# Head of a recommendation-tower kernel: the load order on two queues, and the engine that adds the table bases

## The diff under test

Three edits, all in the first few microseconds. ScalarE waits for the two memsets and runs its one warm activation first, and issues its three loads behind it. SyncE waits until the ids have landed before it issues `bias9` and `sel9`. The addition of the table bases leaves POOL, with its wait for the ids, and becomes VectorE's first instruction; POOL waits for the semaphore `rows_ready` alone.

```diff
         def _(sp):
             sp.dma_start(index_parts[:, :], t["index_parts"]).then_inc(l_ids, 16)
             sp.dma_start(proj_w[:, :], t["proj_w"]).then_inc(l_proj, 16)
+            sp.wait_ge(l_ids, 16)
             sp.dma_start(bias9[:, 0:E], t["bs"].partition_broadcast(P)).then_inc(l_nine, 16)
             sp.dma_start(sel9[:, :, :], t["sel9"]).then_inc(l_nine, 16)
...
             pool.wait_ge(consts_ready, 10)
-            pool.wait_ge(l_ids, 16)
...
-            pool.tensor_tensor(rows_at[:, :, :], ids.rearrange("p (h k) -> p h k", k=HALF),
-                               bases.unsqueeze(1).to_broadcast([P, NG * TILES // HALF, HALF]),
-                               ALU.add).then_inc(rows_ready, 1)
             pool.wait_ge(rows_ready, 1)
             gather(range(STEPS))
...
         def _(act):
+            act.wait_ge(consts_ready, 2)
+            act.activation(warm[:, :], eps[:, :], ACT.Sqrt)
             act.dma_start(comb_w[:, :], t["comb_w"]).then_inc(l_comb, 16)
             act.dma_start(wdT[:, :, :], t["wdT"]).then_inc(l_dense, 16)
             act.dma_start(denseT[:, :, :], t["denseT"]).then_inc(l_dense, 16)
...
-            act.wait_ge(consts_ready, 2)
-            act.activation(warm[:, :], eps[:, :], ACT.Sqrt)
             for tick in range(START, END):
...
+            dve.wait_ge(l_ids, 16)
+            dve.tensor_tensor(rows_at[:, :, :], ids.rearrange("p (h k) -> p h k", k=HALF),
+                              bases.unsqueeze(1).to_broadcast([P, NG * TILES // HALF, HALF]),
+                              ALU.add).then_inc(rows_ready, 1)
             for tick in range(START, END):
```

## The program it belongs to

```
rows    = [tbl_f[ids[:, f]] for f in range(26)]      # 512 x 26 embedding rows of 64 floats
s       = layer_norm(rows @ Ws.T) * gs + bs          # to 128 features
y       = layer_norm over 32 of (Wsi applied over the 26 fields) * gsi + bsi
x       = layer_norm(dense @ Wd.T) * gd + bd         # dense path, 128 features
items   = concat(x, y)                               # 33 items per sample
flat    = lower triangle of items @ items.T          # 528 pair products
z       = layer_norm(flat @ Wl.T)[:, :384] * gl + bl
h1      = relu(concat(z, dense) @ W_top1 + b_top1)
h2      = relu(h1 @ W_top2 + b_top2)
out     = h2 @ W_top3                                # 512 x 1
```

## Baseline

| what | value |
|---|---|
| median of 3 runs | 181.1 us |
| all runs | 179.42, 181.12, 181.10 us |
| span of the profiled execution | 216.2 us |
| instructions in it | 3315 |
| mean granted TensorE clock in it | 0.865 |

### Its profile

How to read it: one execution, slowest core, us unless ns; L and a number is a source line. 1 busy time by engine, 2 the same in 40 slices (tenths; PEclk the granted TensorE clock), 3 DMA queues, 4 the chain that set the end, 5 groups by cost and what they waited for, 6 DMA issues and landing times.

```text
span 216.2 us, 3315 instructions
## 1 busy us (share of the span) xinstructions
PE 163.0 (75%) x1189; PEld 110.3 (51%) x1189; DVE 120.7 (56%) x325; ACT 78.7 (36%) x221; POOL 107.9 (50%) x139
## 2 busy tenths in 40 slices
PE   0373406489859698686699689789969999978985
PEld 0171303354645356444275576385649676448574
DVE  1405200997384445766665818559548689876410
ACT  2103001051546354414424234444233655463152
POOL 4777774571665646667545666656755000352000
PEclk9996555859979799969589959799997999999999
DMA  6211891010111101231001112211101011000000
GB/s 210 82 28 26 270 352 25 12 27 15 18 24 20 27 16 21 52 78 37 18 17 23 26 27 55 70 30 24 25 18 28 19 49 33 0 2 3 0 0 0
DMA packets 9730, 9.76 MB, mean 45 GB/s; under 512 B 3666, under 2 KB 7378, under 8 KB 9459
## 3 DMA queue, kind: packets, MB, share of 16 engines
q0 software_dynamic: 3328, 3.41, 8.1%
q1 hardware_dynamic: 5954, 5.18, 7.6%
q10 hardware_dynamic: 432, 0.97, 1.4%
HBM read 7.98 MB, written 0.00 MB: 37 GB/s over the span
## 4 chain that ended last, share of the span: by engine, by line
PE 45%; another core or an unknown queue 17%; DVE 16%; ACT 10%; issue 9%; DMA 2%; SPq 0%; ACTq 0%; DVEq 0%
PE pz L487 7%; PE pc L451 6%; PE pf L503 5%; PE py L472 4%; PE tu L434 4%; PE pf L529 3%; PE tu L424 3%; PE pf L522 3%; DVE y_ms L1091 3%; ACT gram L783 2%; PE py L503 2%; PE py L467 2%; DMA proj_w<-proj_w_dram 2%; PE pf L605 2%
## 5 line engine op out<-in xcount | busy, mean ns | idle before, releaser
L389 POOL DMA_INDIRECT emb<-tables_dram,rows_at x104 | 100.0, 961 | 61.2 <-PE tu L424 26.4
L487 PE MATMUL pz<-T 128*64 128x67 f32 x512 | 24.4, 242 | 9.7 <-ACT gram L783 4.0
L451 PE MATMUL pc<-wbd,emb 128*128 128x192 f32 (+4 forms) x128 | 30.0, 344 | 1.4 <-issue 1.1
L451 PEld LDWEIGHTS pc<-wbd,emb 128*128 128x128 f32 x128 | 20.7, 206 | 20.1 <-issue 17.1
L487 PEld LDWEIGHTS pz<-T 128*64 128x64 f32 x512 | 19.9, 149 | 18.4 <-issue 12.9
L1091 DVE TENSOR_REDUCE y_ms<-ysq 128x16 f32<-128x512 f32 x32 | 20.4, 679 | 12.6 <-ACT ysq L772 12.4
L757 ACT ACTIVATE embT<-tu 128x256 f32<-128x256 f32 x26 | 9.9, 380 | 43.3 <-PE tu L424 31.0
L434 PE MATMUL tu<-mbd,embT 128*128 128x128 f32 x104 | 19.2, 313 | 3.8 <-issue 2.3
L472 PE MATMUL py<-cs,wg 64*128 64x512 f32 x64 | 21.1, 746 | 0.0
L783 ACT ACTIVATE gram<-pz 128x268 f32<-128x268 f32 x32 | 12.5, 389 | 23.7 <-remote 12.6
L1100 DVE TENSOR_TENSOR T<-py,y_r 128x512 f32<-128x512 f32 x32 | 20.6, 687 | 0.6
(11 more groups left out here) (142 smaller groups left out, 208.4 us busy)
## 6 DMA issues: line engine op xcount, KB each, us to landing
emb<-tables_dram,rows_at POOLq DMA_INDIRECT x104, 2.4
z<-gram SPq DMA_DIRECT2D x48, 32.0 KB
w<-w_dram SPq DMA_DIRECT2D x1, 1280.0 KB
wl<-wl_dram SPq DMA_DIRECT2D x1, 1024.0 KB
denseT<-denseT_dram ACTq DMA_DIRECT2D x1, 512.0 KB
w<-w_dram SPq DMA_DIRECT2D x1, 512.0 KB
comb_w<-comb_w_dram ACTq DMA_DIRECT2D x1, 311.0 KB, 3.3
sel<-sel_dram SPq DMA_DIRECT2D x1, 240.0 KB
```

The source lines that it names most:

```text
L389: pool.indirect_dma_start(emb[:, 2 * pair + half, :], None, t["tables"], bass.IndirectOffsetOnAxis(ap=rows_at[:, 2 * g + half, j:j + 1], a ...
L451: mm = pe.matmul(PC[m % NPC][:, :, :].rearrange("p b c -> p (b c)")[:, col:col + n], of, wbd[:, :, :].rearrange("p b c -> p (b c)")[:, at: ...
L487: mm = pe.matmul(PZ[2 * PR * h:2 * PR * h + 2 * PR, ITEMS * b:ITEMS * (b + 1)], of[:, 0:2 * PR], of, start=True, stop=True)
```

## Measured

New time over old: 0.9931, so faster.

| | before | changed |
|---|---|---|
| median of 22 runs each, us | 181.13 | 180.09 |
| ratio, 95% interval | | 0.9931 [0.9909, 0.9953] |
| profiled span, us | 216.2 | 178.7 |
| first gather starts, us | 5.12 | 3.94 |
| ids, issue to landing, us | 3.4 | 2.0 |

The change is worth 1.04 us, 0.7%. So where the text compares edits it uses medians of all runs, each against before's in its own group. Such a difference has a standard error of some 0.3 us, and of 0.4 to 0.5 us where a kernel has six runs; one of half a microsecond is therefore not clear of the noise.

What follows compares the result with a forecast made beforehand. The prediction took the gathers' start, length and a tail to bound the kernel. Its terms -1.35 (ids), -0.12 (addition) and +0.2 (early gathers) gave about -1.3, from 181.1 to 179.8 us; range 178.1 to 181.6.

Steps and rivals of the forecast that it cites:

- The bound: Whole span: the 104 gathers' start, length and a tail set the time; a shift of the head reaches the end.
- Rival two: Behind the head: PE sets the pace mid-way and soaks up half the gain; 180.5 us, chance 0.13.
- The ids: Head: with ACT's loads behind the warm activation, ids land in 2.05 us instead of 3.4; -1.35 us, ends 0 and -1.85.
- rival one: Head: the ids don't land sooner, as 3.4 us may be a load's cost there; 181.2 us, chance 0.15.
- The price of ACT's loads: Head: loads leave 1.73 us later, wdT is centred by 10.0, before PE's dense projection near 10.7; cost nothing.
- SP's wait: Head: bias9 and sel9 leave later, with some 29 us of cover; cost nothing, and some 300 KB leave the ids' way.
- The addition on DVE: Before the first gather: earlier start -0.12, shorter addition -0.10, signal to POOL +0.10; sum -0.12 us, between -0.3 and +0.2.
- The early gathers: First gathers: one or two more may be long beside ACT's loads and DVE's centring; +0.2 us, between 0 and +0.9.
- Rival three: First six gathers: all take 1.19 us, perhaps slowed by VectorE's centring, giving back some 1.0 us; 180.6 us, chance 0.10.
- Rival four: PE's clock: the shift adds lower-clock stretches, 1.75 us each; 183.3 us with two more, chance 0.07.

Runs made afterwards that it cites:

- the second profile of before: The kernel before, unchanged, profiled once more; this execution took 181.46 us.
- the two memsets: The changed kernel with a POOL memset of 128 x 2048, which nothing reads, run twice ahead of the first gather; 183.71 us.
- the set-up ahead: The changed kernel without POOL's wait for its own ten memsets ahead of the first gather; 179.81 us, ratio 0.9882 to before.
- The longer lead: The changed kernel with ACT waiting until the ids have landed before issuing its three loads; 180.52 us, ratio 0.9972.
- the 13 profiles without the stall: All profiles here but the kernel before's first, of 216.2 us, in which ACT, PE and DVE stood still for 14 us while POOL ran on.

## Review

### Why the prediction was right, step by step

**The bound.** Right in what it forecast, and half right in why. The argument that POOL can't wait much in the runs was made from two sums, because the profile at hand said otherwise; the second profile of before shows 0.9 us of waiting for PE in place of 26.4. What is wrong is the chain through nearly all of the span, "the gathers' start, their length and a tail": the chain leaves the gathers at the 20th, and from 33 us on PE sets the pace. And the shift passes on: SP's late loads left at 20.54 us, against 21.82 in the first profile, and from the two memsets (6.97 us, +2.36) to the set-up ahead (3.14, -1.54) the time moves by 3.90 us, give or take 0.5, for 3.83 of the gather. Rival two had this right, that PE sets the pace mid-way, and still falls: PE's stretch begins when a gather lands, so it moves with the head and soaks up nothing that shows.

**The ids.** The size was right, 2.0 us measured against 2.05 taken, and rival one falls. The reason was only half right. I had ACT's loads leave at 2.47, behind the activation; they left at 1.02, and that lead was enough. The step that failed is the one that reads an order of instructions on ACT as an order in time: the load stands behind the activation in the program, and left at 1.02, while the table load ran (0.75 to 2.03) and before the activation began (2.04).

**The price of ACT's loads.** Put at nothing, and nothing it was, but not on the figures given: with loads 0.28 us later `wdT` was centred at 8.13, not by 10.0, and the cover wasn't tried. The longer lead tried it, and then PE waited for `wdT` until 12.23, well past the 10.7 that I had named as the limit. It still cost nothing that shows. As the step said, without the cover PE comes later to the dense projection, 12.28 for 10.76; but PE has gathers to wait for behind it (until 20.34 and 20.57), and the end loses nothing that shows.

**SP's wait.** Right: nothing. That its 300 KB leave the way of the ids was wrong: alone it left the ids at 3.6 us.

**The addition on DVE.** Wrong in sign. Taken: -0.12, between -0.3 and +0.2. Measured in the gather's start: 1.16 us from the addition's start to the gather in place of 0.78, less 0.12 of earlier start, so +0.26; in time +0.39. The signal itself costs about what I took, 0.12. What I had missed is that the 0.41 us behind POOL's own addition is the uncovered rest of some 0.78 us that pass from POOL's resumption to its first gather. I read them as a set-up that runs beside POOL's own addition. The profiles show no such instruction; what they show is that 0.62 us go when POOL's other wait is taken out, and that with a memset in front the gather follows it by 0.28. Without that other wait the first gather comes 0.55 us behind the landing (2.59 to 3.14), and DVE's addition beats POOL's 0.91.

**The early gathers.** Taken as +0.2; the first four took 1.11, 0.94, 0.94 and 1.09, 4.08 in all, against 4.24 in the second profile of before (1.13, 1.13, 1.04, 0.94), so -0.16. With that the terms are -1.4, +0.26 and -0.16, in sum -1.3, against a measured -1.04, a difference within the noise. So the forecast's -1.27 was luck in part: it was 0.38 too low on the addition and 0.36 too high on the gathers, and the two cancelled.

Rival three didn't come in size, some 1.0 us lost, but what it named is there. In the second profile of before, the second gather starts at 6.67, while VectorE's centring of `comb_w` runs until 6.97, and takes 1.13; the third starts at 8.10, before that of `wdT` ends at 8.33, and takes 1.04. In the changed kernel it is the fourth, at 7.86 against 8.13, and it takes 1.09. Each is long by what was left of VectorE's instruction, less 0.11 to 0.13 us. In the set-up ahead 0.53 us were left, and the third gather took 1.36. In the 13 profiles without the stall 15 gathers behind the first start inside one of these two centrings, and all are like this; two of them, with at most 0.04 us left, lose nothing. Of the gathers behind the first, the 406 that started with VectorE idle took 0.94 to 0.95 us, and so did the 125 that started inside its product `prod`, one input of which lies in PSUM. So the trace agrees with the rule that spoke for the rival (the Trainium skill, SBUF — State Buffer, Who interferes with whom): an instruction with two SBUF inputs, where it comes first, holds the gather back until it ends. One that starts later, as at 6.05 beside the gather from 5.36, left that gather at 0.94. The first gather's 1.13, which the prediction took for a sign, is none: the first takes 1.11 to 1.13 also where VectorE runs no such instruction beside it (1.13 from 3.54 with ACT's edit alone, 1.11 from 3.14 in the set-up ahead). The changed kernel has one such meeting in place of two, which is most of the -0.16.

**The clock.** Rival four did not come: the granted clock was 0.952 in the changed kernel's profile and 0.943 in the second one of before, and the times follow the head's shift throughout, within the noise.

### What to carry to other kernels

At the head, ask which load the longest chain waits for, and let it alone go first: a quarter of a microsecond of lead over the other queue's three loads, the first of them five times its size, saved 1.4 us of its landing here, and one semaphore wait on the other queue is enough to get it. When a step moves to another engine, compare the time from its input to its consumer's start, not the two durations: what ran beside the old step on the same engine is uncovered. When a profile is much longer than the runs, profile again before trusting its waits, and its chain. Where an indirect DMA of GpSimd starts while VectorE works on two SBUF inputs, count what is left of VectorE's instruction, here less 0.12 us, as the gather's delay.

### What the runs showed that was not expected

ACT issued its three loads from 1.02 us on, while its table load ran from 0.75 to 2.03. The ids' landing depended by degrees on their lead over the other queue's loads: 3.4 to 3.6, 2.6 and 1.8 to 2.1 us for 0, 0.13 and 0.28 us. From POOL's resumption to its first gather 0.78 us pass, whether its own addition runs in them (2.76 to 3.54, 2.96 to 3.74) or nothing does (3.16, which is the addition's end and the signal's 0.12, to 3.94); where the gather's was the only wait, 0.28 us passed from the addition's end. The integer addition on DVE shows up as an instruction of its own kind over 208 16-bit columns, 0.27 us for 104 integers.
